# A gated cross-attention and expert block on eight cores: five masked maxima units in three banks, the query scale moved into the norm

## The chip, the cores and the metric

The kernel runs on all 8 cores of one Trainium2 chip. Each core takes 8 of the 64 entries of the batch and works alone; the time is that of the slowest core, in device microseconds. Below, a core's engines are TensorE (PE), VectorE (DVE), ScalarE (ACT), GpSimd (POOL) and SyncE (SP), the last for transfers alone.

## What is computed

One entry has 256 tokens of 256 channels and a context of 120 rows. Cut to what matters:

```python
q = layernorm(x) @ Wq + bq            # 16 heads of 16
k, v = ctx @ Wk + bk, ctx @ Wv + bv
att = where(causal & mask, q k^T / sqrt(16), -1e9)
x = x + tanh(g_x) * (softmax(att) @ v @ Wo + bo)
n = layernorm(x)                      # then the routed part:
p = softmax(n @ w_router)             # 16 experts, the best 2 of each token, 32 slots for each expert
h = silu(n_e @ w_gate) * (n_e @ w_fc) # n_e: the tokens in the slots of an expert
x = x + tanh(g_f) * sum over the 2 experts of p * (h @ w_proj)
```

## The kernel before, in words

The queue of each engine is written out by hand in program order; every dependence is a wait on a counter of another engine (the helper `Steps` names the counts), and an engine that waits holds up all that stands behind it in its queue, its DMA issues too. A prologue prepares entries 0 and 1. Then a loop of steps b = 0 to 7 runs, in which each engine does in one fixed order: the maxima of entry b, the projections of entry b + 1, the end of the attention of entry b - 1, the scores and exponentials of entry b, the turning of the keys and queries of entry b + 1, and the first preparation of entry b + 2 (its mask, moments and norm). Behind the loop come the experts in two groups of four entries, and the combination.

The parts that the change touches:

- **Scores are computed twice.** In the first pass ("maxima", L1205 and on) eight units u = 0 to 7, each 128 tokens and four heads, go to PSUM, and VectorE takes the maximum of each (L746). A unit starts from the mask: TensorE multiplies it with a scaled identity (L1224), or, for units for which `masked` is true (u of 4 and more, from step 1 on), ScalarE writes it into the bank beforehand (`masks`, L518) and TensorE only adds. The units use four banks in turn, so a mask of unit u waits for the reduction of unit u - 4. In the second pass the scores go turned into the same four banks and ScalarE takes exponentials (L530), with the shift that was built from the maxima (L513).
- **Precision.** Queries and keys are held as a high half (rounded) and a low half (the rest), four columns per head. The query of an entry: VectorE adds the bias (L787). ScalarE writes the high halves of the first 128 tokens, scaled by `qscale` (L509), VectorE those of the second (L794) and all four low halves (L802). `qscale` is 1/4, or 0 for tokens that may see no key; it comes from VectorE's `rows` (L742, L744), which needs GpSimd's mask work (`allowed`, L333).
- **The norm of an entry.** VectorE takes moments (L710, L715), GpSimd the inverse deviation (L360, L362), VectorE the norm itself (L720). TensorE turns it (L1150), ScalarE copies it (L497), VectorE makes its low half (L758), and the key/value product (L1167) and the query product (L1174) read both.
- **GpSimd's step** (L410): mask of entry b + 2, inverse deviation of the second norm (L381), input plus bias of entry b + 1 (`with_bias`, L375), inverse deviation of entry b + 2, low half of the second norm (L388), mask rows (L352, L354), low half of the context (L367).
- **ScalarE's step** (L615): the copy of the turned input, the loads of entry b + 2 (three DMAs on its own queue, L475 to L482, after `with_bias(b)`), the high half of the second norm, the masks, the keys, the shifts, the exponentials with the query half between the second and the third, and the copies of turned keys and queries. The key/value product also waits for the low half of the context.
- **TensorE's step** (L1421): units 0 and 1, turn the inputs, turn the heads of entry b - 1 (L1277), units 2 and 3, key/value product, units 4 and 5, turn the heads again (L1284), first query product, units 6 and 7, output product (L1291), shifts (L1238), second query product, scores (L1254, L1255), second norm turned (L1301), keys turned (L1187), and values (L1268) with queries turned (L1201) between them.
- **The prologue** on TensorE warms the array with matmuls on ones (`keep_warm`), multiplies keys and queries of entry 0, turns them and then multiplies the values.

Of the kernel before, what the change touches and what calls it, by code (L numbers as in the profile page):

```python
# [28 lines left out]
ALU = mybir.AluOpType  # L29
# [5 lines left out]
P = 128  # L35
# [13 lines left out]
EPS = 1e-5  # L49
SLOTS = E * CAP  # L50
# [21 lines left out]
def build(nc, x, ctx_in, mask, g_x, g_f, Wk, bk, Wq, bq, Wv, bv, Wo, bo, w_r, w_fc, w_gate, w_proj,  # L72
          c_ident, c_upper, c_causal, c_iota, c_first, c_shift, out):
    st = ExitStack()
    with st:
# [121 lines left out]
        masked = lambda b, u: b >= 1 and u >= 4  # L197
# [20 lines left out]
        gps_a = steps("gps_a", "veps rstd")  # L218
# [4 lines left out]
        dve_a = steps("dve_a", "xn xl kf klo qf qhi1 qlo0 qlo1")  # L223
# [4 lines left out]
        act_a = steps("act_a", "xnT khi qhi0 kTa qT0a qT0b qT1a qT1b")  # L228
# [4 lines left out]
        act_f = steps("act_f", " ".join(f"mask{u}" for u in range(4, 8)))  # L233
# [56 lines left out]
        def _(sp):  # L290
# [17 lines left out]
            for entry, landed in KEYS + QUERIES[:1]:  # L308
                table([entry], landed)
# [22 lines left out]
        def _(gp):  # L332
# [24 lines left out]
            def scale_in(b):  # L357
# [4 lines left out]
                nc.gpsimd.tensor_tensor(rstd[:, :], veps[:, :], power[:, :], ALU.pow).then_inc(gps_a.sem, 1)  # L362
# [47 lines left out]
            def step(b):  # L410
# [28 lines left out]
            gp.wait_ge(act_c.sem, act_c.upto("k_hi"))  # L439
            nc.gpsimd.tensor_tensor(wkv[:, 1, :, 0:C], staged_k, wkv[:, 0, :, 0:C], ALU.subtract).then_inc(gps_c.sem, 1)  # L440
            gp.wait_ge(act_c.sem, act_c.upto("q_hi"))
# [28 lines left out]
        def _(act):  # L470
# [34 lines left out]
            def split_q(b):  # L505
                act.wait_ge(dve_a.sem, dve_a.upto("qf", b))
                if b == 0:
                    act.wait_ge(dve_r.sem, dve_r.upto("row", 0))
                nc.scalar.activation(qcat[:, 0, :, 0:4:2, :], qf[:, 0, :].rearrange("p (h d) -> p h d", h=H)  # L509
                                     .unsqueeze(2).broadcast_to([P, H, 2, HD]), ACT.Copy,  # L510
                                     scale=qscale[:, b % 2, 0:1]).then_inc(act_a.sem, 1)
# [6 lines left out]
            def masks(b, units):  # L518

                for u in units:  # L520
                    act.wait_ge(gps_r.sem, gps_r.upto("maskneg", b))
                    act.wait_ge(dve_b.sem, dve_b.upto(f"max{u - 4}", b))
                    nc.scalar.activation(score_banks[u % 4][:, 0:4 * SP2].rearrange("p (h k) -> p h k", h=4),
# [1041 lines left out]
```

## Time and profile before

| | us |
|---|---|
| median of 3 runs (lowest, highest) | 265.49 (263.48, 267.34) |
| the profiled execution | 264.62 |
| its span on core 3, the slowest | 262.8 |
| spans of the other cores | 254.5 to 259.0 |
| TensorE busy on core 3 | 238.0 (91%) |
| VectorE | 204.3 (78%) |
| ScalarE | 144.4 (55%) |
| GpSimd | 96.4 (37%) |

The profile shows one execution on its slowest core. Busy time is the time in which an engine's instructions run; matmuls overlap, and their ends are modelled, so that the start of the next one says more than the length of one. DMA issues of ScalarE's queue are shown as ACTq. Steps are told by the start of unit 0 on TensorE: step 0 at 20.50 us, step 1 at 40.86, step 2 at 60.38, step 3 at 78.72, step 4 at 97.27, step 5 at 117.46, step 6 at 135.79, step 7 at 155.85.

### The profile page before, as it was taken

How to read it: one execution, taken by the hardware profiler on the slowest of the kernel's cores; microseconds unless marked ns; L12 is line 12 of the kernel's file. 1: busy time of each engine (PE TensorE's matmuls, PEld its weight loads, DVE VectorE, ACT ScalarE, POOL GpSimd, SP SyncE). 2: the span in 40 equal slices, each digit the busy share in tenths (PEclk: the TensorE clock that was granted, in tenths of full speed). 3: DMA queues.
4: the chain of work that ended last, by engine and by line, in shares of the span. 5: the costliest groups of instructions: out<-in, count | busy, mean ns of one | idle time of the engine just before them, and what ended most of it. 6: DMA issues, size and time to landing. Idle time of an engine off the chain costs nothing. (4 is left out here: it accounts for less than half of the span.)

```text
span 262.8 us, 5277 instructions; the slowest of 8 cores (254.5 to 262.8 us)
## 1 busy us (share of the span) xinstructions
PE 238.0 (91%) x2007; PEld 196.9 (75%) x2007; DVE 204.3 (78%) x471; ACT 144.4 (55%) x291; POOL 96.4 (37%) x143
## 2 busy tenths in 40 slices
PE   5957799989999999999997997999998979996894
PEld 1745688968978979969976976878896657973784
DVE  1288889889999999979999896554778991862865
ACT  2354198487598596787695693654244532244310
POOL 5464453144345343352360300100152277474320
PEclk9997999999999999999999998899999999999799
DMA  6750264623623702002000000000000642316235
GB/s 137 182 167 0 66 181 121 156 92 62 156 88 63 212 32 67 0 2 63 0 4 0 2 0 2 0 0 2 0 2 2 199 123 79 104 60 177 88 99 200
DMA packets 24824, 19.65 MB, mean 75 GB/s; under 512 B 4192, under 2 KB 24032, under 8 KB 24800
## 3 DMA queue, kind: packets, MB, share of 16 engines
q1 hardware_dynamic: 18896, 13.42, 18.0%
q10 hardware_dynamic: 4944, 3.28, 5.2%
q0 software_dynamic: 960, 2.62, 3.8%
q8 instruction: 16, 0.26, 0.4%
q14 instruction: 8, 0.07, 0.1%
HBM read 14.60 MB, written 4.72 MB: 74 GB/s over the span
## 5 line engine op out<-in xcount | busy, mean ns | idle before, releaser
L381 POOL TENSOR_TENSOR veps<-mv,epst 128x2 f32<-128x2 f32 x8 | 1.6, 195 | 70.3 <-DVE mv L715 70.3
L752 DVE TENSOR_REDUCE shiftq<-ps_score 128x4 fp32r<-128x480 f32 x32 | 19.5, 649 | 2.3 <-PE ps_score L1228 2.2
L530 ACT ACTIVATE work<-ps_score 120x512 f32<-120x512 f32 x32 | 17.6, 611 | 6.6 <-PE ps_score L1255 6.6
L1406 PE MATMUL ps_out<-wp,hid 128*32 128x256 f32 x256 | 17.3, 397 | 3.7 <-DVE kcat L977 2.0
L752 DVE TENSOR_REDUCE shiftq<-ps_max 128x4 fp32r<-128x480 f32 x32 | 19.4, 648 | 1.1 <-PE ps_max L1228 1.1
L1201 PEld LDWEIGHTS ps_in<-ident_r,qcat 128*128 128x128 f32 x128 | 12.1, 140 | 8.8 <-DVE qcat L802 5.4
L543 ACT CAST qT<-ps_in 128x512 fp32r<-128x512 f32 x32 | 17.4, 606 | 1.2 <-PE ps_in L1201 1.2
L530 ACT ACTIVATE work<-ps_max 120x512 f32<-120x512 f32 x32 | 17.7, 625 | 0.0
L1291 PE MATMUL ps_out<-back_rows,turn_rows 128*128 128x256 f32 x64 | 16.7, 408 | 0.2 <-ACT turn_rows L553 0.2
L1268 PE MATMUL ps_out<-work,vext 120*32 120x256 f32 x256 | 16.9, 384 | 0.0
L1201 PE MATMUL ps_in<-ident_r,qcat 128*128 128x128 f32 x128 | 14.3, 253 | 2.7 <-DVE qcat L802 2.3
L1254 PE MATMUL ps_score<-qT,kbd 128*120 128x256 f32 x64 | 16.3, 288 | 0.5 <-ACT shiftT L516 0.5
L1254 PE MATMUL ps_max<-qT,kbd 128*120 128x256 f32 x64 | 16.6, 293 | 0.0
L1255 PE MATMUL ps_max<-shiftT,shift 128*120 128x256 f32 x64 | 15.9, 281 | 0.0
L1406 PEld LDWEIGHTS ps_out<-wp,hid 128*32 128x32 f32 x256 | 7.8, 111 | 10.8 <-ACT xnT L612 2.4
L1255 PE MATMUL ps_score<-shiftT,shift 128*120 128x256 f32 x64 | 15.8, 281 | 0.0
L516 ACT CAST shiftT<-ps_max 128x256 fp32r<-128x256 f32 x16 | 5.2, 376 | 17.0 <-PE ps_max L1238 17.0
L1228 PE MATMUL ps_score<-kbd,qT 128*128 128x240 f32 x64 | 14.3, 340 | 0.0
L802 DVE SCALAR_TENSOR_TENSOR qcat<-rows_qy,qscale,qcat 128x256 fp32r<-128x256 f32 x32 | 13.9, 491 | 0.1
L1291 PEld LDWEIGHTS ps_out<-back_rows,turn_rows 128*128 128x128 f32 x64 | 12.3, 201 | 2.0 <-ACT turn_rows L553 0.4
L720 DVE TENSOR_SCALAR turn_rows<-xin,mv,rstd 128x256 f32<-128x256 f32 x16 | 11.7, 770 | 2.5 <-POOL rstd L362 1.2
L1228 PE MATMUL ps_max<-kbd,qT 128*128 128x240 f32 x64 | 13.3, 324 | 0.0
(223 smaller groups left out, 715.3 us busy)
## 6 DMA issues: line engine op xcount, KB each, us to landing
wg<-in_L_ffn_w_gate SPq DMA_DIRECT2D x4, 512.0 KB, 5.1
wf<-in_L_ffn_w_fc SPq DMA_DIRECT2D x4, 512.0 KB, 7.0
wp<-in_L_ffn_w_proj SPq DMA_DIRECT2D x4, 512.0 KB, 8.4
xin<-in_x ACTq DMA_DIRECT2D x6, 256.0 KB, 2.8
out<-x SPq DMA_DIRECT2D x5, 256.0 KB
outputs<-staged SPq DMA_DIRECT2D x2, 512.0 KB, 3.5
out<-x ACTq DMA_DIRECT2D x3, 256.0 KB
in_rows<-in_ctx ACTq DMA_DIRECT2D x6, 120.0 KB, 3.2
```

The source lines that it names most:

```text
L530: nc.scalar.activation(pT[0:S2, 2 * u:2 * u + 2, :], score_banks[u % 4][0:S2, :] .rearrange("p (h t) -> p h t", h=2), ACT.Exp).then_inc(ac ...
L543: nc.scalar.copy(qT[:, 4 * f:4 * f + 4, t * P:(t + 1) * P], ps["in"][f][:, :].rearrange("p (g t) -> p g t", g=4)).then_inc(act_a.sem, 1)
L720: ins = V.tensor_scalar(dst[:, t, :], src[:, t, :], mv_[:, t, 0:1], rs_[:, t:t + 1], ALU.subtract, ALU.mult)
L752: V.tensor_reduce(shiftq[:, s, t, quad // 2, 4 * (quad % 2):4 * (quad % 2) + 4], score_banks[u % 4][:, 0:4 * SP2].rearrange("p (h k) -> p ...
L802: ins = V.scalar_tensor_tensor(qcat[:, t, :, r, :], heads(qf[:, t, :]), qscale[:, b % 2, t:t + 1], qcat[:, t, :, 0, :], ALU.mult, ALU.subt ...
L1201: ins = tr(ps["in"][f][:, g * P:(g + 1) * P].bitcast(F32R), flat(qcat[:, t])[:, (4 * f + g) * P:(4 * f + g + 1) * P], ident_r[:, :])
L1228: ins = mm(bank[:, p * 2 * SP2:(p + 1) * 2 * SP2], qT[:, g, t * P:(t + 1) * P], kbd[:, HP * g:HP * (g + 1), :].rearrange("p h k -> p (h k) ...
L1254: mm(dst, kbd[:, h, 0:S2], qT[:, u, :], start=True, stop=False)
L1255: ins = mm(dst, shift[:, h % MH, :], shiftT[:, h // MH, :], start=False, stop=True)
L1268: ins = mm(bank[32 * j:32 * (j + 1), (g % 2) * T:(g % 2 + 1) * T], vext[:, b % 2, 4 * g + j, :], pT[0:S2, 4 * g + j, :], start=True, stop= ...
L1291: ins = mm(ps["out"][1][:, t * C:(t + 1) * C], yT[:, c, t * P:(t + 1) * P], wo[:, c, :], start=c == 0, stop=c == CC - 1)
L1406: ins = mm(ps["out"][f][j * CAP:(j + 1) * CAP, (q % 2) * C:(q % 2 + 1) * C], hid[:, e, b * CAP:(b + 1) * CAP], wp[:, e, :], start=True, st ...
```

## The change

- **Maxima.** The units use three banks (`max_banks`), and `masked` holds from u = 3. ScalarE writes five masks: units 3 and 4 behind the loads, 5 and 6 behind the high half of the second norm, 7 behind the turned heads. A mask waits for the reduction of unit u - 3.
- **Query scale.** From entry 2 on GpSimd multiplies the inverse deviation by `qscale`, so that the norm and the query product are scaled; the bias is scaled and added in one operation for each 128 tokens (`qf0`, `qf1`). For entries 0 and 1 (`FIRST`) VectorE scales the bias first and the product afterwards.
- **Query halves.** ScalarE writes both high halves by plain copies; GpSimd subtracts both low halves, one operation of 512 elements each (`low_queries`); for entry 0 VectorE does it.
- **GpSimd** waits for the norm of entry b + 2 before `with_bias`, the low half, the mask rows and the low context.
- **Prologue.** One load earlier for the query weights, GpSimd's low weights behind the first queries and behind the norm of entry 1, the value product and value bias of entry 0 inside step 0, `rows(1)` behind units 2 and 3, and more warm-up matmuls (8 to 13, 3 to 9).

```diff
+FIRST = 2
...
+        max_banks = ps["max"] + ps["score"][1:]
-        masked = lambda b, u: b >= 1 and u >= 4
+        masked = lambda b, u: b >= 1 and u >= 3
...
-            for entry, landed in KEYS + QUERIES[:1]:
+            for entry, landed in KEYS[:1] + QUERIES[:1] + KEYS[1:]:
...
+                if b >= FIRST:
+                    gp.wait_ge(dve_r.sem, dve_r.upto("row", b))
+                    gp.wait_ge(gps_a.sem, gps_a.upto("pow", b))
+                    nc.gpsimd.tensor_tensor(rstd[:, :], rstd[:, :], qscale[:, b % 2], ALU.mult).then_inc(gps_a.sem, 1)
+
+            def low_queries(b):
+                for t in range(TT):
+                    gp.wait_ge(act_a.sem, act_a.upto(f"qhi{t}", b))
+                    nc.gpsimd.tensor_tensor(qcat[:, t, :, 1:4:2, :], qf[:, t, :].rearrange("p (h d) -> p h d", h=H).unsqueeze(2)
+                                            .broadcast_to([P, H, 2, HD]), qcat[:, t, :, 0:4:2, :], ALU.subtract).then_inc(gps_q.sem, 1)
...
                 if nxt:
-                    with_bias(b + 1)
+                    low_queries(b + 1)
                 if nxt2:
                     scale_in(b + 2)
+                    gp.wait_ge(dve_a.sem, dve_a.upto("xn", b + 2))
+                if nxt:
+                    with_bias(b + 1)
...
             gp.wait_ge(act_c.sem, act_c.upto("k_hi"))
+            mask_rows(0)
+            gp.wait_ge(act_c.sem, act_c.upto("q_hi"))
+            gp.wait_ge(dve_q.sem, dve_q.upto("qlo1"))
...
-            mask_rows(0)
-            allowed(1)
             scale_in(1)
             gp.wait_ge(act_c.sem, act_c.upto("v_hi"))
+            gp.wait_ge(dve_a.sem, dve_a.upto("xn", 1))
...
             low_context(1)
+            allowed(1)
             mask_rows(1)
...
             def split_q(b):
+                for t in range(TT):
+                    act.wait_ge(dve_a.sem, dve_a.upto(f"qf{t}", b))
+                    nc.scalar.copy(qcat[:, t, :, 0:4:2, :], qf[:, t, :].rearrange("p (h d) -> p h d", h=H).unsqueeze(2)
+                                   .broadcast_to([P, H, 2, HD])).then_inc(act_a.sem, 1)
...
-                    act.wait_ge(dve_b.sem, dve_b.upto(f"max{u - 4}", b))
+                    act.wait_ge(dve_b.sem, dve_b.upto(f"max{u - 3}", b))
...
                 if b + 2 < B:
                     load(b + 2)
+                if prev and cur:
+                    masks(b, (3, 4))
                 if 2 <= b < GB + 2:
                     high_half(b - 2)
                 if prev and cur:
-                    masks(b, (4, 5, 6, 7))
+                    masks(b, (5, 6))
                 if nxt:
                     split_k(b + 1)
...
                 if prev:
                     heads_turned(b - 1)
+                if prev and cur:
+                    masks(b, (7,))
...
             def bias_q(b):
+                dve.wait_ge(dve_r.sem, dve_r.upto("row", b))
...
+                for t in range(TT):
+                    product, scale = ps["in"][1][:, t * C:(t + 1) * C], qscale[:, b % 2, t:t + 1]
+                    if b < FIRST:
+                        V.scalar_tensor_tensor(qf[:, t, :], product, scale, y[:, t, :], ALU.mult, ALU.add).then_inc(dve_a.sem, 1)
                     else:
+                        V.scalar_tensor_tensor(qf[:, t, :], bqb[:, :], scale, product, ALU.mult, ALU.add).then_inc(dve_a.sem, 2 - t)
...
                 if b == 0:
-                    rows(1)
+                    bias_v(0)
                     gated_bias()
                 if cur:
                     maxima(b, (2, 3))
+                if b == 0:
+                    rows(1)
...
-                if nxt:
-                    split_q(b + 1)
...
+                    elif u >= 3:
+                        pe.wait_ge(dve_b.sem, dve_b.upto(f"max{u - 3}", b))
+                    elif u < 2 and b >= 1:
+                        pe.wait_ge(act_s.sem, act_s.upto(f"e{u + 6}", b - 1))
...
                 maxima(b, (0, 1))
+                if b == 0:
+                    pe.wait_ge(wv_in, 16)
+                    project_first(staged_v, 1).then_inc(pe_first.sem, 1)
...
-            keep_warm(8)
+            keep_warm(13)
...
-            keep_warm(3)
+            keep_warm(9)
             for t in range(TT):
                 turn_q(0, t)
-            pe.wait_ge(wv_in, 16)
-            project_first(staged_v, 1).then_inc(pe_first.sem, 1)
```

## Rows read from the trace of the kernel before

**Rows 1.** Busy time of each engine on the profile's page.

```profile
PE 238.0 (91%) x2007; PEld 196.9 (75%) x2007; DVE 204.3 (78%) x471; ACT 144.4 (55%) x291; POOL 96.4 (37%) x143
```

**Rows 2.** Stretches (steps 2, 3, 6): length, busy PE, PEld, DVE, ACT, POOL, clock, DMA.

```profile
60.38:78.72 18.34, 18.34 (x161) 16.09 (x160) 17.48 (x41) 14.15 (x30) 6.97 (x12) 1.00 0.44 109
78.72:97.27 18.55, 18.53 (x161) 16.11 (x161) 17.93 (x42) 14.20 (x31) 7.91 (x14) 1.00 0.41 109
...
135.79:155.85 20.06, 18.64 (x160) 16.05 (x160) 18.92 (x45) 14.18 (x31) 4.83 (x8) 1.00 0.00 1
```

**Rows 3.** Timeline of TensorE (start, duration, engine, line), steps 1 and 3.

```profile
55.62 0.66 PE L1301 MATMUL ps_in<-ident,xn 128*128 128x128 f32 x4 [1.08 <-DVE xn L720]
...
81.55 0.38 PE L1224 MATMUL ps_max<-maskneg,bigident 128*128 128x480 bf16 x1
...
81.98 1.55 PE L1167 MATMUL ps_in<-wkv,cT 128*120 128x512 f32 x6
83.37 0.67 PE L1228 MATMUL ps_score<-kbd,qT 128*128 128x240 f32 x4
...
85.62 1.93 PE L1291 MATMUL ps_out<-back_rows,turn_rows 128*128 128x256 f32 x8
```

**Rows 4.** Timeline of ScalarE and of its queue, step 3.

```profile
80.45 0.59 ACT L497 CAST xnT<-ps_in 128x512 fp32r<-128x512 f32 x1 [0.41 <-PE ps_in L1150]
...
81.39 0.48 ACTq L482 DMA_DIRECT2D in_rows<-in_ctx  x1
81.91 0.62 ACT L572 CAST xh<-xn 128x512 fp32r<-128x512 f32 x1 [0.87 <-POOL cT L367]
82.43 0.57 ACT L523 ACTIVATE ps_score<-maskneg 128x480 f32<-128x480 bf16 x1
...
84.42 0.61 ACT L502 CAST kcat<-in_rows 120x512 fp32r<-120x512 f32 x1
84.93 0.57 ACT L553 COPY turn_rows<-ps_out 128x512 f32<-128x512 f32 x1
...
90.16 0.72 ACT L509 ACTIVATE qcat<-rows_qy,qscale 128x512 fp32r<-128x512 f32 x1
...
90.77 1.09 ACT L530 ACTIVATE work<-ps_max 120x512 f32<-120x512 f32 x2
```

**Rows 5.** Timeline of VectorE and GpSimd, step 3 and tail; costliest groups.

```profile
L802 DVE SCALAR_TENSOR_TENSOR qcat<-rows_qy,qscale,qcat 128x256 fp32r<-128x256 f32 x32 | 13.9, 491 | 0.1
...
84.50 1.21 DVE L752 TENSOR_REDUCE shiftq<-ps_score 128x4 fp32r<-128x480 f32 x2
...
96.17 1.28 POOL L388 TENSOR_TENSOR xl<-xn,xh 128x512 fp32r<-128x512 f32 x1
96.38 1.81 DVE L720 TENSOR_SCALAR turn_rows<-xin,mv,rstd 128x256 f32<-128x256 f32 x2
...
99.14 0.70 POOL L367 TENSOR_TENSOR cT<-in_rows,cT 128x240 fp32r<-128x240 f32 x1
...
186.70 0.74 DVE L720 TENSOR_SCALAR xn<-x,mv,rstd 128x256 f32<-128x256 f32 x2 [1.14 <-issue]
```

**Rows 6.** Timeline of TensorE, step 6.

```profile
140.61 1.62 PE L1167 MATMUL ps_in<-wkv,cT 128*120 128x512 f32 x6 [1.39 <-DVE xnT L758]
```

**Rows 7.** Timeline of the prologue and step 0: VectorE, GpSimd, ScalarE.

```profile
21.35 1.99 DVE L720 TENSOR_SCALAR turn_rows<-xin,mv,rstd 128x256 f32<-128x256 f32 x2 [1.14 <-issue]
...
25.44 0.39 DVE L742 TENSOR_REDUCE anyk<-back_rows 128x2 f32<-128x240 f32 x1
...
25.94 0.64 DVE L1005 CAST upper<-work 128x128 bf16<-128x128 f32 x1
26.50 0.69 DVE L1007 TENSOR_SCALAR biases<-biases,tg_x 128x256 f32<-128x256 f32 x1
...
27.60 1.30 POOL L375 TENSOR_TENSOR xb<-xin,biases 128x512 f32<-128x512 f32 x1
...
31.08 0.62 ACT L502 CAST kcat<-in_rows 120x512 fp32r<-120x512 f32 x1 [5.45 <-issue]
```

More of the change, by code:

```diff
@@ L217, in build @@
         gps_r = steps("gps_r", "cast allow maskneg")
-        gps_a = steps("gps_a", "veps rstd")
+        gps_a = steps("gps_a", "veps pow rstd")
         gps_x = steps("gps_x", "xb")
@@ L222, in build @@
         dve_n = steps("dve_n", "stats aggr")
-        dve_a = steps("dve_a", "xn xl kf klo qf qhi1 qlo0 qlo1")
+        dve_a = steps("dve_a", "xn xl kf klo sb qf0 qf1")
+        dve_q, gps_q = steps("dve_q", "qlo0 qlo1"), steps("gps_q", "qlo0 qlo1")
         dve_k = steps("dve_k", "kTb")
@@ L227, in build @@
         act_l = steps("act_l", "cT")
-        act_a = steps("act_a", "xnT khi qhi0 kTa qT0a qT0b qT1a qT1b")
+        act_a = steps("act_a", "xnT khi qhi0 qhi1 kTa qT0a qT0b qT1a qT1b")
         pe_a = steps("pe_a", "xnT kv q kTa kTb qT0a qT0b qT1a qT1b")
@@ L232, in build @@
         act_b = steps("act_b", "shT0 shT1")
-        act_f = steps("act_f", " ".join(f"mask{u}" for u in range(4, 8)))
+        act_f = steps("act_f", " ".join(f"mask{u}" for u in range(3, 8)))
         pe_s = steps("pe_s", " ".join(f"s{u}" for u in range(8)))
@@ L804, in split_q, with low_queries @@
-                    ins.then_inc(dve_a.sem, 1)
+                    product, scale = ps["in"][1][:, t * C:(t + 1) * C], qscale[:, b % 2, t:t + 1]
+                    if b < FIRST:
+                        V.scalar_tensor_tensor(qf[:, t, :], product, scale, y[:, t, :], ALU.mult, ALU.add).then_inc(dve_a.sem, 1)
+                    else:
+                        V.scalar_tensor_tensor(qf[:, t, :], bqb[:, :], scale, product, ALU.mult, ALU.add).then_inc(dve_a.sem, 2 - t)
+            def low_queries():
+                for t in range(TT):
+                    dve.wait_ge(act_a.sem, act_a.upto(f"qhi{t}", 0))
+                    V.tensor_tensor(qcat[:, t, :, 1:4:2, :], heads(qf[:, t, :]).unsqueeze(2).broadcast_to([P, H, 2, HD]),
+                                    qcat[:, t, :, 0:4:2, :], ALU.subtract).then_inc(dve_q.sem, 1)
@@ L1066, in _ @@
             split_k(0)
+            rows(0)
             bias_q(0)
-            rows(0)
-            split_q(0)
+            low_queries()
             dve.wait_ge(gps_c.sem, gps_c.upto("zeros"))
@@ L1073, in _ @@
             norm_in(1)
-            bias_v(0)
             for b in range(B):
@@ L1191, in turn_q @@
             def turn_q(b, t):
-                pe.wait_ge(dve_a.sem, dve_a.upto(f"qlo{t}", b))
+                if b:
+                    pe.wait_ge(gps_q.sem, gps_q.upto(f"qlo{t}", b - 1))
+                else:
+                    pe.wait_ge(dve_q.sem, dve_q.upto(f"qlo{t}"))
                 if b:
@@ L1211, in maxima @@
                     t, quad = divmod(u, 4)
-                    bank = score_banks[u % 4]
+                    bank = max_banks[u % 3]
                     if quad == 0:
```

37 lines of the change are left out of this document (6 added, 31 removed).

## The prediction, made before the change was run

> **What bounds the kernel now.** I read the engine shares first [rows 1]: TensorE is busy in 91% of the span, ScalarE in 55%. An average says little here, so I then cut the span into the steps of the entry loop [rows 2]. Steps 2 and 3 take 18.3 and 18.6 us, and TensorE is busy in all of each. Step 6 takes 20.1 us with 1.4 us of TensorE idle. So in the steady steps TensorE's queue has no gap, and whatever makes it wait there is added to the time; work taken from VectorE or GpSimd is worth something only where TensorE waits for it.
>
> The order of time inside step 3 shows who is close behind. On TensorE [rows 3] unit 3 of the maxima starts at 81.55, the key/value product at 81.98, units 4 and 5 at 83.37, the output product at 85.62. ScalarE [rows 4] starts the copy of the turned inputs at 80.45 and its next work only at 81.91: between them its queue issues the three loads of entry b+2, the last at 81.39 for 0.48 us. Later in the step ScalarE sets the pace: the query half (90.16) takes 0.61 us of its time before the next exponential (90.77), and TensorE can turn the next keys only when two banks are free of exponentials 4 and 5. VectorE [rows 5] runs the norm of entry b+2 in 1.81 us beside a GpSimd subtraction of 1.28 us, and only then the first reduction of step 4.
>
> **The masks, part by part.** A unit whose mask TensorE writes is 0.43 us from what follows (81.55 to 81.98); two with ScalarE's masks took 0.67 us in all (83.37), pipelined about 0.31 each. The fifth masked unit, u3, saves TensorE 0.12 us in each of seven steps. But it needs its mask before it runs. In the queue of ScalarE the mask of u3 stands behind the three DMA issues, so it starts where the next work starts today, 81.91, and with 0.57 us for a mask [rows 4] ends at 82.48. TensorE wants u3 at 81.55, and everything behind u3 waits, first the key/value product: 82.48 + 0.31 = 82.79 against 81.98, **+0.8 us**, in each step that has both masks and loads, 1 to 5. The key/value wait also delays VectorE's biases and the reductions of u4 and u5 (84.50 today). With three banks the mask of u7 needs the reduction of u4, not u3. Today u4's reduction (0.6) ends 3.1 us after the key/value product starts (84.50 + 0.6 against 81.98), so now at about 85.8; a mask later it is 86.3 and u7 ends at 86.6, where the output product starts today at 85.62: **+1.0 us** for both mask waits. In step 6, with no loads, the mask of u3 is early and that of u7 alone costs about 0.4; in step 7 about 0.5. The bounds: nothing, if something hides them, and 1.5 us a step, where the issues take longer.
>
> **Query halves.** VectorE loses one high half and four low ones, 32 x 0.491 us over the kernel [rows 5], 2 us a step, and has two short ones more in the bias. TensorE does not wait for these in a steady step, so by itself that is worth nothing. ScalarE gets a second high half between exponentials 1 and 2. The key copy, the same shape, holds it 0.51 us (84.42 to 84.93, [rows 4]); two of them against the 0.61 of today are +0.41. Exponentials 4 and 5, and with them the turn of the keys, come 0.4 us later; nothing covers that where TensorE is full: **+0.4** in steps 0 and 2 to 6. In step 1 TensorE waits 1.08 us for the second norm there [rows 3], which covers it. The Trainium skill (ScalarE: Activation LUTs, Rules for kernel authors) budgets about 0.3 us for an ACTIVATE and 0.83 ns for an element, an estimate of 0.72 us for 512 elements. It would make the sum about 1.2 us larger; the pitch in the rows is shorter, and I use that.
>
> GpSimd gets two low halves. Its nearest row is the 512-element subtraction, 1.28 us [rows 5]; two take 2.6 us, and a stride may make it 4. The second is ready near 94.5, about 3 us after the second high half, and TensorE turns the second query tile last in the step, which ends at 97.27: hidden. Then come the inverse deviation and the new multiplication by the query scale, short operations on two elements, while VectorE still copies keys. Behind GpSimd's new wait for the norm stand four jobs, the bias, the low half, the masks and the low context. The last three run from 96.17 to 99.84 today, 3.7 us, and the bias of 512 elements adds 1.3 (the prologue's took 1.30, [rows 7]): 5.0 us. The last must be ready for the key/value product of the next step. From a norm that ends near 97.1 (96.38 + 0.74) it is ready at 102.1, against a product at 97.27 + 3.26 today, 100.5, and about 102.2 with the waits above. Just covered, by the waits alone.
>
> **GpSimd behind the norm.** Undisturbed, a norm took 0.74 us in the tail; beside GpSimd 1.81 [rows 5]. That frees 1.1 us of VectorE, but TensorE waits for it little: step 3, which stands behind such a norm, is 0.2 us longer than step 2 [rows 2], and I take the same of step 4. The Trainium skill (SBUF — State Buffer, Who interferes with whom) says that a VectorE operation in a two-port mode and GpSimd exclude each other for a whole instruction; the 1.81 beside 0.74 agrees with it, and the term stays as the rows give it. Step 6 is different: there the norm and the first part of the routing hold VectorE back, and TensorE waits 1.39 us for the low inputs until 140.61 [rows 6]. VectorE is 2 us and more earlier after the change, so this goes: **-1.4**.
>
> **The prologue.** VectorE's norm of entry 1 starts at 21.35 and takes 1.99 us, and "any" comes at 25.44 [rows 7]. With GpSimd quiet and the value bias later, the norm can end near 20.4, 3 us earlier. But the row step of entry 1 now stands behind the value bias, the gated bias (0.64 + 0.69), and two more reductions (1.2): with the first two reductions and the low inputs 5 us behind the norm, about 25.4 again. From it hang GpSimd's masks and the input bias of entry 0 at 27.60, for which ScalarE waits before it may issue the loads, and only at 31.08, idle for 5.45 us, does it reach the keys, the shifts and the exponentials. So what is won before is waited for there. I take -0.5; the ends are -3.3 (all of the earlier norm arrives) and +1.0 (the additional warm-up matmuls delay the queries). The warm-up itself, the swapped key and query loads (0.5 us on the queue) and the value product behind the first two units lie inside these ends.
>
> **The sum.** Step 0 +0.4, step 1 +1.0, steps 2 and 5 +1.4 each, steps 3 and 4 +1.2 each (1.4 less 0.2), step 6 +0.4 +0.4 -0.1 -1.4 = -0.7, step 7 +0.5, prologue -0.5: +5.9 us. The profiled execution took 264.62 us with a span of 262.8, so 264.6 + 5.9 = **270.5 us**. The median of the runs is 265.49, 0.9 above that execution.
>
> **The rivals.** (1) The mask waits cost nothing, because the ring of three turns out loose. Then 2.4 for the ScalarE copies stand against 1.4 + 0.4 + 0.5 + 0.8 for the masks of TensorE: about 264. For it: VectorE is relieved; against it: ScalarE's queue is seen blocked for 1.46 us at just this place. (2) Faster, the other side: the prologue's gain arrives. It decides from the point where the input bias of entry 0 comes before about 27: then 3.3 more stand on the good side of rival 1, and with a free ScalarE near 259. Against it: the 5.45 us for which the loads block ScalarE. (3) GpSimd becomes the bound: its low halves take 2 us each or its tail of 5.0 us starts later, and the key/value product of steps 3 to 6 waits up to 1 us more: 274.5. (4) The change does not do what it says: GpSimd, quiet in the first norm of a step, now works beside the second one, where it can slow it as much; that alone moves no time, and it is inside the cases above.
>
> **Chances.** Forecast 0.50, rival 1 0.26, rival 2 0.11, rival 3 0.13. 2% (5.3 us) is about what a measurement of this kernel tells from no change. The forecast's own range, 267 to 274, lies across +2%, so it is split: slower 0.44, within 0.44, faster 0.12. The range: rival 1 reaches down to 261, rival 3 up to 275.5; outside lie most of rival 2 and the ends, 2 in 10.
>
> **What would show it.** Right: in the trace after, TensorE idle before unit 3 by about 0.9 us with ScalarE's mask as releaser, in steps 1 to 5, none in step 6; ScalarE's mask of u3 directly behind its DMA issues; steps 2 and 5 at 19.7 us; the key/value wait of step 6 gone; the first shift copy at 31 to 32 us as now. Wrong: a steady step at 18.3 or less, or a first exponential 3 us earlier. If the key/value product waits for GpSimd's low context, it is rival 3.

## The result: 3.8% slower, more than forecast

The changed kernel takes 277.49 us in the median of four executions (273.59 to 280.91), the kernel before 264.49 us beside it (263.18 to 267.34). In two of the four, the profiled one among them, some cores ran longer at a lower clock; the ratio, 1.038 with a 95% interval of 1.028 to 1.048, goes by the other two (273.59 and 275.29 us) alone. The profiled execution took 279.69 us; its eight cores span 267.6 to 277.9 us, so I read steps on single cores, or as the median over the eight. The page of its slowest core, to be read beside [rows 1]:

```profile
span 277.9 us, 5310 instructions; the slowest of 8 cores (267.6 to 277.9 us)
PE 243.4 (88%) x2011; PEld 198.3 (71%) x2011; DVE 189.3 (68%) x445; ACT 151.5 (55%) x306; POOL 114.5 (41%) x163
```

The work did move: VectorE has 15 us less, GpSimd 18 us more, ScalarE 7 more. But TensorE, busy in all of a step before [rows 2], now has gaps. The windows of core 6 show it: steps 2, 3 and 6 of the changed kernel (time, then the busy time of the engines, then the granted clock).

```profile
62.80:82.97 20.17, 18.55 (x160) 15.93 (x160) 15.35 (x37) 15.14 (x33) 8.93 (x16) 1.00 0.38 99
82.97:103.14 20.17, 18.58 (x160) 15.96 (x160) 15.34 (x37) 15.18 (x33) 10.59 (x17) 1.00 0.38 100
145.15:165.52 20.37, 18.86 (x159) 16.02 (x159) 16.97 (x39) 15.09 (x33) 8.47 (x10) 1.00 0.01 1
```

TensorE works 18.55 of 20.17 us, nearly what a whole step took before; the rest is waiting. The waits of core 1 name the waits (in us, with their number and the longest), and the order of time in step 3 of the same core shows them:

```profile
PE ps_max L1249 <- ACT ps_max L539: 8.4, 13, 1.1
...
PE ps_in L1322 <- DVE xn L740: 1.7, 1, 1.7
```

```profile
86.82 0.56 PE L1249 MATMUL ps_max<-kbd,qT 128*128 128x240 f32 x2
...
89.24 0.47 ACTq L500 DMA_DIRECT2D in_rows<-in_ctx  x1
...
89.81 1.06 ACT L539 ACTIVATE ps_max<-maskneg 128x480 f32<-128x480 bf16 x2 [0.93 <-POOL shiftq L357]
...
90.44 0.49 PE L1249 MATMUL ps_max<-kbd,qT 128*128 128x240 f32 x2 [0.88 <-ACT ps_max L539]
90.77 1.54 PE L1187 MATMUL ps_in<-wkv,cT 128*120 128x512 f32 x6
...
93.47 0.58 ACT L569 COPY turn_rows<-ps_out 128x512 f32<-128x512 f32 x1
...
93.95 0.58 ACT L539 ACTIVATE ps_max<-maskneg 128x480 f32<-128x480 bf16 x1
...
94.58 0.50 PE L1249 MATMUL ps_max<-kbd,qT 128*128 128x240 f32 x2 [0.35 <-ACT ps_max L539]
```

This is the picture of the forecast: ScalarE's mask of unit 3 directly behind the last DMA issue (89.24 + 0.47), TensorE idle 0.88 us before the unit (90.44), the key/value product right behind it (90.77), and a second wait at unit 7 (94.58), whose mask stands behind the copy of the turned heads (93.47). "shiftq L357" is the releaser only by name: GpSimd writes the mask rows of an entry two steps ahead, and the queue was held by the issues. In experiment 3, where the issues stand behind it, this mask starts at 83.17 us on core 6 while L357 runs until 84.01.

Where the time went, step by step. A step runs from its unit 0 to the next one's; each number is the median over the eight cores of the profiled execution.

```
                        before    after   difference  forecast
start of step 1          40.52    41.91      +1.4       -0.1
step 1                   19.52    23.42      +3.9       +1.0
step 2                   18.33    20.16      +1.8       +1.4
step 3                   18.55    20.16      +1.6       +1.2
step 4                   20.22    21.81      +1.6       +1.2
step 5                   18.33    20.16      +1.8       +1.4
step 6                   20.06    20.36      +0.3       -0.7
step 7 and the tail     101.00   102.92      +1.9       +0.5
sum                                         +14.3       +5.9
```

### The profile page after: what moved, and what is told of

It reads as the page before. It is cut to its first block and busy times, and to the rows that moved or that the text cites. A ratio compares the mean times of both kernels' runs of the same rounds, so it can differ in the third digit from the quotient of the medians.

```text
span 277.9 us, 5310 instructions; the slowest of 8 cores (267.6 to 277.9 us)
## 1 busy us (share of the span) xinstructions
PE 243.4 (88%) x2011; PEld 198.3 (71%) x2011; DVE 189.3 (68%) x445; ACT 151.5 (55%) x306; POOL 114.5 (41%) x163
## 3 DMA queue, kind: packets, MB, share of 16 engines
q1 hardware_dynamic: 18896, 13.42, 18.3%
q10 hardware_dynamic: 4944, 3.28, 4.9%
## 5 line engine op out<-in xcount | busy, mean ns | idle before, releaser
L772 DVE TENSOR_REDUCE shiftq<-ps_max 128x4 fp32r<-128x480 f32 x48 | 30.5, 651 | 16.9 <-PE ps_max L1249 16.9
L1249 PE MATMUL ps_max<-kbd,qT 128*128 128x240 f32 x96 | 23.3, 337 | 8.4 <-ACT ps_max L539 8.4
L1249 PEld LDWEIGHTS ps_max<-kbd,qT 128*128 128x128 f32 x96 | 17.3, 199 | 11.8 <-ACT ps_max L539 10.9
L1427 PE MATMUL ps_out<-wp,hid 128*32 128x256 f32 x256 | 18.5, 412 | 3.9 <-DVE kcat L998 2.0
L375 POOL TENSOR_TENSOR qcat<-rows_qy,qcat 128x512 fp32r<-128x512 f32 x14 | 18.1, 1314 | 3.4 <-ACT qcat L526 3.4
L539 ACT ACTIVATE ps_max<-maskneg 128x480 f32<-128x480 bf16 x28 | 15.6, 570 | 6.3 <-POOL shiftq L357 2.8
L1275 PE MATMUL ps_score<-qT,kbd 128*120 128x256 f32 x64 | 17.1, 298 | 1.8 <-ACT shiftT L532 1.8
L1276 PE MATMUL ps_score<-shiftT,shift 128*120 128x256 f32 x64 | 16.5, 289 | 0.0
L389 POOL TENSOR_TENSOR xb<-xin,biases 128x512 f32<-128x512 f32 x8 | 10.5, 1307 | 11.6 <-DVE turn_rows L740 11.6
L1275 PEld LDWEIGHTS ps_max<-qT,kbd 128*120 128x120 f32 x64 | 12.1, 189 | 3.3 <-ACT work L546 3.2
```

The lines of the kernel that those rows point to most:

```text
L375: nc.gpsimd.tensor_tensor(qcat[:, t, :, 1:4:2, :], qf[:, t, :].rearrange("p (h d) -> p h d", h=H).unsqueeze(2) .broadcast_to([P, H, 2, HD] ...
L772: V.tensor_reduce(shiftq[:, s, t, quad // 2, 4 * (quad % 2):4 * (quad % 2) + 4], max_banks[u % 3][:, 0:4 * SP2].rearrange("p (h k) -> p h ...
L1249: ins = mm(bank[:, p * 2 * SP2:(p + 1) * 2 * SP2], qT[:, g, t * P:(t + 1) * P], kbd[:, HP * g:HP * (g + 1), :].rearrange("p h k -> p (h k) ...
L1275: mm(dst, kbd[:, h, 0:S2], qT[:, u, :], start=True, stop=False)
L1276: ins = mm(dst, shift[:, h % MH, :], shiftT[:, h // MH, :], start=False, stop=True)
L1427: ins = mm(ps["out"][f][j * CAP:(j + 1) * CAP, (q % 2) * C:(q % 2 + 1) * C], hid[:, e, b * CAP:(b + 1) * CAP], wp[:, e, :], start=True, st ...
```

## The experiments

The table at the end of this section has the steps of every kernel. Each edit is against the changed kernel unless it says otherwise.

**1. The masks alone.** The kernel before with the three banks and five masks of the change, and nothing else of it.

> The kernel before with the mask part of the change alone: three banks, five masks, masks 3 and 4 behind the loads, mask 7 behind the turned heads. Theory A (TensorE waits for masks 3 and 7, which stand late in ScalarE's queue): steps 2, 3 and 5 go from 18.3 to 18.6 us to about 19.7, step 1 by 1.4 or a little more, step 6 less because it waits for VectorE there anyway; 7 to 8 us on the whole, ratio about 1.03. Rival B (the masks cost nothing by themselves; the time comes from ScalarE's second copy and from GpSimd's order): no change, ratio 0.995 to 1.005, the steady steps at 18.2.

275.43 us against 265.64, so most of the loss. Steps 1 to 5 are +1.4 us each, step 6 +0.6, step 7 +0.9 up to its output product (7.47 us after unit 0, 6.56 before).

**2. Everything but the masks.**

```diff
-        max_banks = ps["max"] + ps["score"][1:]
-        masked = lambda b, u: b >= 1 and u >= 3
+        masked = lambda b, u: b >= 1 and u >= 4
...
-                if prev and cur:
-                    masks(b, (3, 4))
...
-                    masks(b, (5, 6))
+                    masks(b, (4, 5, 6, 7))
```

> The changed kernel with the mask part undone: four banks, four masks as before; query scale, query halves, GpSimd's order and the prologue stay changed. Theory A: steps 2, 3 and 5 fall from 20.16 us to about 18.7, the 0.4 us of the second copy being what is left over the kernel before; the time falls by 7 to 9 us, to 1.01 to 1.02 of the kernel before. Rival B: the steps stay near 20 and the time falls by less than 2 us. What stays in any case by theory C (GpSimd's low halves slow the second norm of step 1, and the clock falls in steps 0 and 1): 2 to 5 us in steps 0 and 1.

268.03 us, ratio 1.009 (1.004 to 1.013). Steps 2 and 5 are +0.4 and +0.9, steps 3 and 4 +0.5 and +0.6, step 6 is 0.3 shorter than before, but step 1 is 2.4 longer: a cost of step 1 that is not the masks.

**3. The masks of units 3 and 4 ahead of the loads.**

```diff
+                if prev and cur:
+                    masks(b, (3, 4))
                 if b + 2 < B:
                     load(b + 2)
-                if prev and cur:
-                    masks(b, (3, 4))
```

> The changed kernel with masks 3 and 4 ahead of the three loads in ScalarE's queue, nothing else moved. Theory A says that of the wait before unit 3 most is the queue issuing the loads: the wait falls from 0.9 us to that which the reduction of unit 0 and one mask leave, at most 0.2; steps 1 to 5 are 0.7 to 0.9 us shorter each, 3.5 to 4.5 us in all. Rival D (the ring of three is too tight by itself: the mask waits for the reduction, wherever it stands): the steps stay at 20.16, the time within 1 us of the changed kernel.

272.87 us, ratio 1.025 (1.014 to 1.036). Steps 1 and 2 fall by 0.9 and 0.8, steps 3 to 5 by 0.3 to 0.5. The wait of unit 3 is gone from steps 1 to 5, and another shows (core 6, the whole execution):

```profile
PE ps_max L1249 <- ACT ps_max L539: 3.7, 8, 0.9
...
PE ps_in L1187 <- POOL cT L381: 1.4, 3, 0.5
```

The key/value product now waits for GpSimd's low context, 0.4 to 0.5 us in each of steps 3 to 5: rival 3's mechanism, covered in the changed kernel only by the mask wait ahead of it.

**4. The ring of three without the early mask.** The kernel before with three banks, but TensorE writes the mask of unit 3 itself (`masked` from u = 4, `masks(b, (4, 5, 6))` behind the high half of the second norm, `masks(b, (7,))` behind the turned heads).

> The kernel before with the three banks of the change but four masks from ScalarE, all but the last behind the high half of the second norm; TensorE writes the mask of unit 3 itself. It parts the +1.4 us a step that the masks alone cost. Theory A (unit 3's mask behind the three DMA issues is most of it, +0.9 to +1.2, and the ring of three with the mask of unit 7 behind the turned heads +0.2 to +0.5): steps 2, 3, 5 at 18.5 to 18.9 us against 18.3 to 18.6 before and 19.7 to 19.95 with the masks alone; time 266 to 269. Rival B (the ring of three is the loss, by the mask of unit 7 and the reductions that units 3 to 7 wait for): steps at 19.3 us or more, and the time 271 or more. Rival C (both waits are in series, so that taking one away gives the whole 1.4 back): steps at 18.3 to 18.4, time 264 to 266.

267.16 us, ratio 1.012 (1.004 to 1.020). Steps 2 and 5 take 18.92 us, +0.6 over before, and 0.8 less than with five masks. Core 6, step 3:

```profile
83.68 1.56 PE L1170 MATMUL ps_in<-wkv,cT 128*120 128x512 f32 x6
...
86.50 0.58 ACT L554 COPY turn_rows<-ps_out 128x512 f32<-128x512 f32 x1
...
86.98 0.58 ACT L524 ACTIVATE ps_max<-maskneg 128x480 f32<-128x480 bf16 x1
...
87.61 0.49 PE L1229 MATMUL ps_max<-kbd,qT 128*128 128x240 f32 x2 [0.36 <-ACT ps_max L524]
87.94 1.89 PE L1292 MATMUL ps_out<-back_rows,turn_rows 128*128 128x256 f32 x8
```

The key/value product stands 3.28 us behind unit 0 (80.40), as before (3.26), and the output product 4.26 us behind that, against 3.64 in [rows 3]: +0.6 at unit 7. The bank of unit 7 is free when VectorE's reduction of unit 4 ends, at 86.84; the copy holds the mask 0.14 us longer. So the 1.4 us of a step are 0.8 at unit 3 and 0.6 at unit 7, one after the other.

**5. One high half of the queries back on VectorE.**

```diff
-                for t in range(TT):
+                for t in range(1):
                     act.wait_ge(dve_a.sem, dve_a.upto(f"qf{t}", b))
...
+                V.tensor_copy(qcat[:, 1, :, 0:4:2, :], ...)   # on VectorE, behind qf1
```

> The changed kernel with the second high half on VectorE again (a plain copy behind the scaled bias); ScalarE has one copy between exponentials 1 and 2, as before the change. Theory: ScalarE's copy is what sets the turn of the keys later, so the part of a steady step from the output product to the next unit 0 falls from 12.03 us to 11.6 and the step from 20.16 to about 19.8; seven steps, 2.5 to 3 us on the whole. Rival: TensorE is held by something else there (the values, the low halves of GpSimd), and the step stays at 20.1 to 20.2.

283.23 us, ratio 1.063 (1.055 to 1.072): slower still, steps 2, 3 and 5 at 21.15 us. ScalarE's second copy had held something back. Core 0, step 3:

```profile
98.94 2.53 POOL L375 TENSOR_TENSOR qcat<-rows_qy,qcat 128x512 fp32r<-128x512 f32 x2 [0.18 <-ACT qcat L526]
99.06 1.19 DVE L764 TENSOR_SCALAR qscale<-anyk 128x2 f32<-128x2 f32 x1
100.17 1.77 DVE L740 TENSOR_SCALAR xn<-x,mv,rstd 128x256 f32<-128x256 f32 x2
...
102.00 0.66 PE L1326 MATMUL ps_in<-ident,xn 128*128 128x128 f32 x4 [1.37 <-DVE xn L740]
```

With the high halves ready early, GpSimd's two low halves run beside the second norm: an operation on two elements takes 1.19 us, the norm 1.77, and TensorE waits for it, in every step.

**6. The low halves behind the second norm.** The changed kernel has the same collision in step 1 alone (core 1):

```profile
57.44 2.52 POOL L375 TENSOR_TENSOR qcat<-rows_qy,qcat 128x512 fp32r<-128x512 f32 x2
...
57.95 0.79 DVE L764 TENSOR_SCALAR qscale<-anyk 128x2 f32<-128x2 f32 x1
...
58.66 1.77 DVE L740 TENSOR_SCALAR xn<-x,mv,rstd 128x256 f32<-128x256 f32 x2
...
60.48 1.11 PE L1322 MATMUL ps_in<-ident,xn 128*128 128x128 f32 x4 [1.67 <-DVE xn L740]
```

TensorE waits 1.67 us, and then the same four matmuls take 1.11 us where they took 0.66 in experiment 5: the clock has fallen. It falls on seven of the eight cores. So I let GpSimd wait for the second norm:

```diff
+                if prev and nxt:
+                    gp.wait_ge(dve_d.sem, dve_d.upto("xn2", b - 1))
                 if nxt:
                     low_queries(b + 1)
```

> The changed kernel in which GpSimd waits for the second norm of the step before it subtracts the low halves; nothing else. Theory C (the low halves slow the second norm, and in step 1, where that norm is late, TensorE waits for it and its clock then falls): the norm takes 0.75 us instead of 1.7, TensorE's wait in step 1 falls from 1.7 to about 0.7 us, step 1 from 22.3 to 23.5 us to about 21.5; the steady steps stay at 20.16, since the halves are still in time; 1 to 2 us in all. Rival: the wait of step 1 comes from the mask transfer and the row step alone, and moves by less than 0.3 us.

272.64 us, ratio 1.034 (1.022 to 1.045). Step 1 takes 20.50 us, 2.9 less and more than I had expected, since TensorE's wait for this norm goes altogether; steps 2 to 6 are the same within 0.01. Part of the 2.9 is the clock: in experiment 8, which keeps the halves beside the norm, step 1 takes 22.0 us on the four cores whose clock stays up and 23.4 to 24.6 on the others, so about 1.5 is the wait and 1.4 the clock. The norm is short again, and the halves begin when it ends (core 6):

```profile
53.67 0.17 DVE L766 TENSOR_SCALAR qscale<-anyk 128x2 f32<-128x2 f32 x1
53.75 0.74 DVE L742 TENSOR_SCALAR xn<-x,mv,rstd 128x256 f32<-128x256 f32 x2
...
54.54 0.66 PE L1324 MATMUL ps_in<-ident,xn 128*128 128x128 f32 x4
54.57 2.54 POOL L375 TENSOR_TENSOR qcat<-rows_qy,qcat 128x512 fp32r<-128x512 f32 x2 [1.37 <-DVE xn L742]
```

The granted clock at this place, in windows of core 6, first the changed kernel, then this one:

```profile
54.00:58.00 4.00, 2.33 (x16) 2.12 (x15) 3.51 (x9) 2.34 (x6) 2.42 (x4) 0.81 0.00 0
58.00:62.00 4.00, 4.00 (x47) 2.35 (x45) 2.05 (x4) 3.00 (x6) 1.83 (x3) 0.76 0.01 4
```

```profile
50.00:54.00 4.00, 3.68 (x30) 3.47 (x30) 2.33 (x10) 3.35 (x7) 2.08 (x5) 1.00 0.71 200
54.00:58.00 4.00, 3.98 (x49) 2.92 (x51) 2.70 (x9) 3.96 (x9) 3.36 (x4) 1.00 0.02 4
```

In the changed kernel TensorE ran part of both stretches at 1.2 GHz (0.81 and 0.76); with the halves moved it ran at 2.4 GHz in both (1.00).

**7. Both together.** Experiments 5 and 6 in one kernel.

> The changed kernel with the second high half on VectorE, as in the run before it, and GpSimd's low halves behind the second norm. In that run the steady step was 21.15 us, with GpSimd's low halves beside VectorE's row step and second norm and 1.4 us of TensorE waiting for that norm. Theory: with the halves behind the norm this wait goes, and what is left shows the price of ScalarE's second copy: steps at 19.7 to 19.85, against 20.16 of the changed kernel. Rival: the longer queue of VectorE or the later low halves hold TensorE instead, and the step stays at 20.1 or more.

Its four times spread from 270.93 to 276.92 and give no ratio; the steps are clear: 20.40, 19.65, 19.91, 21.59, 19.65, those of the masks alone within 0.1 from step 2 to 5. ScalarE's second copy costs 0.51 us in steps 2 and 5 and 0.25 in 3 and 4.

**8. The bias of entry 0 ahead of the masks of entry 1 on GpSimd.**

```diff
-            mask_rows(1)
             gp.wait_ge(dve_c.sem, dve_c.upto("tbo"))
             with_bias(0)
+            mask_rows(1)
```

> The changed kernel with the input bias of entry 0 ahead of the mask rows of entry 1 on GpSimd, nothing else. Theory P (what the prologue won is held up by the loads in ScalarE's queue, which wait for this bias): the loads are issued near 26.5 instead of 28.5 us on core 0, the first shift copy comes 1.5 to 1.9 us earlier, step 1 begins 1.5 us earlier on every core. Rival: the first scores wait for something else and come at the same time; step 1 begins at the same time within 0.3 us.

274.94 us, ratio 1.036 (1.020 to 1.052). Core 6 of the changed kernel and then of this one:

```profile
25.69 1.30 POOL L389 TENSOR_TENSOR xb<-xin,biases 128x512 f32<-128x512 f32 x1
...
27.02 0.42 ACTq L493 DMA_DIRECT2D xin<-in_x  x1
```

```profile
23.91 1.31 POOL L389 TENSOR_TENSOR xb<-xin,biases 128x512 f32<-128x512 f32 x1 [0.43 <-DVE biases L1028]
...
25.25 0.43 ACTq L493 DMA_DIRECT2D xin<-in_x  x1
```

The median of the cores has the input bias at 24.20 instead of 28.55 us, the first load at 25.54 instead of 29.87, and the start of step 1 at 38.64 instead of 41.91: 3.3 us sooner. ScalarE's first shift copy comes at 29.05 instead of 31.90 us, and the rest is the clock of step 0 (experiment 9). Step 1 stays long (22.68), since it keeps the halves beside the norm.

**9. TensorE kept busy in step 0.** Nine more warm-up matmuls in a free bank before the scores of step 0.

> The changed kernel with nine warm-up matmuls, of which nothing is read, on TensorE between the second query product and the first scores of step 0, in the gap of about 2 us that the late shifts leave. Theory K (the clock falls to its lower level in the scores of step 0 because TensorE stood idle before): the granted clock between 30 and 34 us, 0.58 to 0.67 now on four cores, stays near 1 and step 1 begins 0.5 to 1.5 us earlier. Rival: the clock falls all the same, or the scores are paced by ScalarE at either level, and step 1 begins at the same time or later.

277.6 us, ratio 1.045 (1.033 to 1.057). The window 30 to 34 us of core 0, changed kernel and this one:

```profile
30.00:34.00 4.00, 2.79 (x13) 2.79 (x14) 3.14 (x9) 2.45 (x6) 1.34 (x3) 0.58 0.43 98
```

```profile
30.00:34.00 4.00, 3.65 (x31) 3.41 (x30) 1.96 (x9) 3.85 (x8) 2.78 (x3) 1.00 0.65 183
```

The low clock there is gone. The cores differ by 4 to 5 us in when step 1 starts (40.80 in the median, 1.1 sooner), but nearly all of that lies ahead of ScalarE's first shift copy of step 0. From this copy to unit 0 of step 1:

```
                 us                          clock in the 3 us behind the copy
before           9.15 to 9.18 on all cores   1.00
after            10.41 to 10.45 on seven     0.52 to 0.56
                 9.59 on core 7              1.00
8  bias first    9.58 to 9.61 on all cores   1.00
9  warm step 0   9.97 to 10.04 on all cores  1.00
```

So the low clock costs 0.8 us on a core that has it. The nine matmuls keep it up and give 0.4 back; the first scores stand behind them and start 1.06 instead of 0.69 us behind the copy. The 0.4 is too small to show in the time of the whole.

**10. GpSimd's wait for the norm left out.** The line `gp.wait_ge(dve_a.sem, dve_a.upto("xn", b + 2))` is dropped.

> The changed kernel without GpSimd's wait for the norm ahead of the key bias. Theory A (step 6 gained nothing because routing's small operations ran beside GpSimd's low query halves and bias, stretched from 0.36 and 0.56 us to 1.3 each): dropping the wait lets GpSimd go on earlier and changes step 6 by under 0.4, as the halves are still beside routing; the norm runs beside GpSimd's bias again, 1.8 instead of 0.73 us; steps 2, 3, 5 within 0.3 of 20.17, time 275 to 279. Rival (the wait itself holds GpSimd's context behind the norm and costs time at the keys' turn): steps 2, 3, 5 shorter by 0.4 to 0.8 and the time 272 to 275.

Two runs, 274.43 and 280.16 us, too few for a ratio. Steps 2 to 5 are unchanged to 0.01; step 6 falls from 20.36 to 19.89. Core 6, VectorE in step 6, changed kernel and then this one:

```profile
143.00 0.74 DVE L740 TENSOR_SCALAR turn_rows<-xin,mv,rstd 128x256 f32<-128x256 f32 x2
...
143.96 1.32 DVE L874 TENSOR_TENSOR glog<-glog,gm 128x128 f32<-128x128 f32 x1
...
145.32 1.27 DVE L876 SCALAR_TENSOR_TENSOR eq<-glog,first 128x128 f32<-128x128 f32 x1
...
147.26 1.22 DVE L772 TENSOR_REDUCE shiftq<-ps_max 128x4 fp32r<-128x480 f32 x2
```

```profile
142.61 1.93 DVE L739 TENSOR_SCALAR turn_rows<-xin,mv,rstd 128x256 f32<-128x256 f32 x2
...
144.77 0.36 DVE L873 TENSOR_TENSOR glog<-glog,gm 128x128 f32<-128x128 f32 x1
...
145.17 0.56 DVE L875 SCALAR_TENSOR_TENSOR eq<-glog,first 128x128 f32<-128x128 f32 x1
...
146.41 1.22 DVE L771 TENSOR_REDUCE shiftq<-ps_max 128x4 fp32r<-128x480 f32 x2
```

The wait protects the norm (1.93 to 0.74) and puts GpSimd's two 512-element operations beside the routing instead (0.36 to 1.32, 0.56 to 1.27). From the norm's start to the reduction it is 4.26 us with the wait and 3.80 without. I had expected GpSimd's work to stand beside the routing in both; without the wait its long operations are past by then. Even 0.56 is not the undisturbed length of the second routing operation: it still has GpSimd's 240-element mask operations beside it, and behind the loop of the changed kernel, with GpSimd idle, the same operation takes 0.29 (core 6):

```profile
206.04 0.29 DVE L876 SCALAR_TENSOR_TENSOR eq<-glog,first 128x128 f32<-128x128 f32 x1
```

Step 6 also shows a wait that I had not forecast (core 6 of the changed kernel):

```profile
148.01 1.14 ACT L539 ACTIVATE ps_max<-maskneg 128x480 f32<-128x480 bf16 x2 [0.76 <-DVE shiftq L772]
...
148.64 0.49 PE L1249 MATMUL ps_max<-kbd,qT 128*128 128x240 f32 x2 [0.71 <-ACT ps_max L539]
```

The mask of unit 3 needs the reduction of unit 0, and that starts only at 147.26, behind the routing. TensorE waits 0.7 us for it on all eight cores.

**11. The loss mended, with the rest of the change kept.** Four masks as before, low halves behind the second norm, bias first, both high halves on ScalarE.

> As the run before, but with both high halves of the queries on ScalarE as in the changed kernel. Theory A (ScalarE's second copy costs 0.4 a step): steps 2, 3, 5 at 18.75 to 19.2 as in the kernel with the masks alone undone, step 1 at 19.8 to 20.8 and its start at 37.5 to 40, time 264 to 268. Rival (the 0.4 is not the copy): steps as long as in the run before, within 0.1, whatever they are there.

264.06 us against 265.03, ratio 0.996 (0.992 to 1.000).

**12. The same with one high half on VectorE.**

> The changed kernel with four banks and four masks as before, the second high half of the queries back on VectorE, GpSimd's low halves held until the second norm is done, and GpSimd's bias copy of step 0 ahead of its mask copies. Theory A (the loss has three parts that add up: the fifth mask +1.4 a step, the halves beside the second norm +2 to +4 in step 1 alone, ScalarE's second high half +0.4 a step): steps 2, 3, 5 at 18.3 to 18.6 us as before, step 1 at 19.5 to 20.5, start of step 1 at 37.5 to 40, time 262 to 266, no slower than before. Rival B (the halves on GpSimd cost in every step, wherever they stand): steps 2, 3, 5 still at 18.8 to 19.2 and the time 267 to 270. Rival C (VectorE's copy of the high half now runs beside GpSimd's work and is stretched, as in the kernel with the high half back and five masks): steps over 19.5 and the time over 271.

263.14 us, ratio 0.994 (0.989 to 0.999): the best of all, but less than 2% from the kernel before. Steps 2 and 5 are 0.5 shorter than in experiment 11, but steps 3 and 4 are 0.2 longer, 19.31 and not the 18.3 to 18.6 that I had expected for step 3. The waits of core 6 say why:

```profile
PE ps_in L1187 <- POOL cT L380: 3.0, 4, 1.1
```

The key/value product waits for GpSimd's low context, 3.0 us in all and 1.6 in experiment 11. GpSimd has become the bound there, as in experiment 3.

The steps of all kernels, medians over the cores as above:

```
                                  start 1     1      2      3      4      5      6
before                             40.52   19.52  18.33  18.55  20.22  18.33  20.06
after                              41.91   23.42  20.16  20.16  21.81  20.16  20.36
1  masks alone                     41.14   20.95  19.73  19.96  21.62  19.73  20.69
2  masks undone                    41.06   21.96  18.76  19.09  20.78  19.21  19.74
3  masks before loads              40.78   22.51  19.35  19.69  21.34  19.81  20.36
4  three banks, four masks         41.56   20.14  18.92  19.13  20.80  18.92  20.68
5  high half back                  40.83   23.49  21.15  21.16  22.30  21.15  21.15
6  halves behind norm              40.98   20.50  20.17  20.16  21.82  20.16  20.37
7  5 and 6                         40.95   20.40  19.65  19.91  21.59  19.65  20.62
8  bias first                      38.64   22.68  20.17  20.16  21.81  20.16  20.36
9  warm step 0                     40.80   23.41  20.17  20.16  21.82  20.16  20.35
10 no wait for the norm            41.63   23.38  20.16  20.16  21.82  20.16  19.89
11 four masks, order mended        38.54   18.88  19.17  19.10  20.78  19.20  19.73
12 the same, half back             38.65   18.94  18.65  19.31  20.97  18.70  19.98
```

## Why the direction was right and the size was not

The forecast was 270.5 us, +5.9; the ratio of 1.038 is +10.1 on the same base, 274.7. The sign and the main mechanism held, and the sum was 4 us short. The range holds 274.7 only because it was drawn up to 275.5 for rival 3, whose wait is not in steps 1 to 5 of the trace on any core; the forecast's own range ended at 274. Term by term:

**The mask of unit 3, as forecast.** Part of the +1.0 for both waits. Between experiments 4 and 1 it is 0.8 us, and the trace has 0.88 us of idle TensorE behind ScalarE's issues.

**The mask of unit 7, mis-sized.** I priced it at about 0.4 alone (step 6) and let the two overlap: +1.0 together. Experiment 4 has 0.6 for it alone, and with unit 3's 0.8 it makes the whole 1.4 of experiment 1. They do not overlap, since a late unit 3 shifts the key/value product and all behind it by the same time. The mask waits for its bank, as I had it, and then for the end of the copy of the turned heads, 0.14 us more. Over steps 1 to 7 the masks cost 7.0 + 0.6 + 0.9, from the unrounded medians 8.6 us, against 5.8 in my sum: 2.8 missing. In step 6 I had put the wait of unit 3 at nothing, as no loads stand there; it is 0.7 us, for the reduction behind the routing (experiment 10).

**The second high half, as forecast.** +0.4 in steps 2 and 5 and +0.2 beside the quiet norm in steps 3 and 4 stand against 0.43 and 0.20 (after less masks alone). That the value is right by its mechanism is less sure: without the masks it is 0.5 in steps 2 and 5 and below zero in 3 and 4 (experiments 11, 12), where GpSimd sets the pace.

**Low halves "hidden", and rival 4 "moves no time": wrong, 2.5 us.** I asked when TensorE would read the halves and found them in time. I did not ask what they run beside. In step 1 they run beside the second norm, which TensorE waits for already before the change (1.08 us, [rows 3]); that norm grew from 0.73 to 1.77 us, and the wait brought the low clock. Experiment 6 takes it away and leaves +1.0 in step 1. That is my number, but not by my terms: the masks alone make +1.4 there, and the wait of 1.08 us is gone. The cause of that wait was partly there before the change, when the two-element operation ahead of the norm took 0.82 us beside GpSimd's input bias. I had named this neighbour in rival 4 and given it no price: its place was in [rows 3], and the stretch in [rows 5]. The Trainium skill (SBUF — State Buffer, Who interferes with whom) says that an operation of VectorE in a two-port mode and one of GpSimd lock each other out for a whole instruction. The 0.17 us operation on two elements that took 0.79 and 1.19 agrees with it.

**The 1.4 us of step 6, only in part.** Without the masks (experiments 2 and 11) step 6 gained 0.3 us where I had -1.0 (0.4 less 1.4). GpSimd's work, moved behind the norm, met the routing; experiment 10 gives back 0.5 of it. The Trainium skill (SBUF — State Buffer, Who interferes with whom) also says that two inputs in SBUF are enough for VectorE to contend with a GpSimd instruction that reads SBUF. The subtraction that went from 0.36 to 1.32 us has both in SBUF and agrees with it.

**The prologue and step 0: start of step 1 at +1.4 where I had -0.1.** The +0.4 for ScalarE's second copy in step 0 is there: 9.59 against 9.16 us from the first shift copy on, at full clock. What I had put at nothing is the clock, which falls in the scores of step 0 on seven of eight cores, for 0.8 us (experiment 9). The rest lies ahead of the first shift copy, at 31.90 instead of 31.36 us in the median, where I had -0.5. The cores differ by 5 us there, so whether something was lost or won ahead of it stays open. What held up the earlier norm was right: the first load follows the input bias, and that follows GpSimd's masks. Experiment 8 lifts the bias over them, and the start comes 3.3 us sooner than in the changed kernel and 1.9 sooner than before the change, so a good part of the far end of this term (-3.3); its input bias at 24.20 is under the 27 us from which rival 2 was to decide.

**Step 7, +1.9 where I had +0.5.** The output product is 0.9 later (masks). Then six of eight cores lose another 1.7 us up to the first expert product (28.7 us after unit 0), two don't (27.0). Windows of core 0 and core 6 of the changed kernel, both from about 4 us into step 7:

```profile
169.80:173.80 4.00, 2.27 (x13) 1.84 (x14) 3.31 (x9) 2.01 (x4) 0.00 (x0) 1.00 0.00 0
173.80:177.80 4.00, 3.43 (x26) 3.09 (x25) 2.03 (x7) 1.71 (x5) 0.66 (x2) 1.00 0.00 0
```

```profile
169.50:173.50 4.00, 2.30 (x11) 1.92 (x12) 3.01 (x9) 1.99 (x4) 0.00 (x0) 0.88 0.00 0
173.50:177.50 4.00, 3.43 (x13) 2.65 (x12) 1.53 (x3) 0.65 (x2) 0.00 (x0) 0.69 0.00 0
```

The same work and the same idle time, at full clock on one core and not on the other. How many cores lose it is not fixed by the kernel: in experiments 8 and 10, with the same masks, it is two of eight, and with four masks again (experiment 11) one.

**The rivals.** Rival 1 (mask waits cost nothing) fell with the first trace. Against it I had set that ScalarE's queue is blocked for 1.46 us; 0.59 of that is the copy itself, and the issues held the queue for 0.87 [rows 4]. Rival 2's gain was held up by one order on GpSimd. Rival 3 is real, but hidden: it shows once the mask wait goes (experiments 3, 11, 12).

**The sum.** The terms that missed add up: 2.8 for the masks, 2.5 for the halves in step 1 (the 2.9 of that step less 0.4 that is counted with the masks), 1.5 for the prologue and step 0, 0.7 for step 6, 1.0 left over in step 7: 8.5 on the 5.9 forecast, against 14.3 in the table. The ratio says only 10.1. Steps 2 to 5 hardly differ between executions, but the clock losses of steps 0, 1 and 7 (0.8, 1.4 and 1.7 us on a core that has them) do not fall on the same cores each time. Whether they make up the 4 us is not shown, since one execution alone left a trace.

## What to carry over

Work put on a second engine has two prices: when its result is wanted, and what it runs beside; look up both, above all where the critical engine already waits for the neighbour. Here a buffer ring cut by one added its waits in series along the queue (0.8 and 0.6 us a step), so add them, and place a new producer ahead of DMA issues rather than behind them. And a wait on the critical engine hides the next one: taking it away shows who was late behind it.

## What the runs showed that I had not expected

- A small operation can lose most beside GpSimd. VectorE's operation on two elements a partition took 0.17 us, and 0.79 and 1.19 us beside a 512-element subtraction of GpSimd (1.26 each). The second routing operation took 0.29 us with GpSimd idle, 0.56 beside its 240-element mask operations and 1.27 beside its 512-element ones.
- A wait of TensorE can cost more than its length. Around a wait of 1.67 us the granted clock fell, the same four matmuls took 1.11 us instead of 0.66, and step 1 took 1.4 us more than on a core whose clock stayed up. It depends on the core and the execution: in step 7 it came to 1.7 us on six cores of eight, and in experiments 8 and 10, with the same masks, on two.
- Putting less on an engine made the kernel slower: one copy taken from ScalarE let GpSimd start sooner, into the norm, for +1.0 us a step (experiment 5), and behind a wait the same edit gave 0.5 back (experiment 7).
